# Relative attention with query projections one slot sooner and their bias additions behind the maxima of the slot

### What is the reference?

```python
def _L3_attn_ref(x, gamma, beta, Wq, Wk, Wv, Wr, u_bias, v_bias, Wo, bo, rel_pos_emb):
    ...
    q = heads(xn @ Wq)
    k = heads(xn @ Wk)
    v = heads(xn @ Wv)
    r = (r_emb @ Wr).reshape(2 * L - 1, NUM_HEADS, DEPTH).transpose(1, 0, 2)
    AC = jnp.einsum('bhld,bhmd->bhlm', q + u_bias[None, :, None, :], k)
    BD = jnp.einsum('bhld,hrd->bhlr', q + v_bias[None, :, None, :], r)
    score = (AC + _rel_shift(BD)) / jnp.sqrt(jnp.float32(DEPTH))
    attn = jax.nn.softmax(score, axis=-1)
    out = jnp.einsum('bhlm,bhmd->bhld', attn, v)
    out = out.transpose(0, 2, 1, 3).reshape(B, L, D_MODEL)
    return out @ Wo + bo
```

### What does the change do?

Both query projections of each batch stand one slot sooner (8b - 8 and 8b - 7), so the program begins one slot earlier, and in each slot VectorE takes the maxima before it adds the biases to a query half.

```diff
-    FIRST = -AHEAD - 2
+    FIRST = -AHEAD - 3
...
     for b in range(BATCH):
-        side[b * PER - AHEAD - 2] += [("q", b, 0)]
-        side[b * PER - AHEAD - 1] += [("q", b, 1)]
+        side[b * PER - AHEAD - 3] += [("q", b, 0)]
+        side[b * PER - AHEAD - 2] += [("q", b, 1)]
         side[b * PER - 4] += [("k", b, 0)]
...
                         if n == last_of[b, t] + WL + 1:
                             normal(b, t)
+                if 0 <= n < N:
+                    top(n)
                 for kind, b, j in side[n]:
                     if kind == "q":
                         query(b, j)
-                if 0 <= n < N:
-                    top(n)
```

### What did one profiled run look like?

One profiled execution on the slowest core, in us unless ns is written; L12 is line 12 of the kernel. 1 busy time (PEld: TensorE's weight loads), 2 busy tenths in 40 slices (PEclk: granted clock), 3 DMA queues, 4 the chain that ended last, 5 costly groups with the idle time before them and its releaser, 6 DMA issues. The chain is left out here.

```text
span 3945.1 us, 101870 instructions
## 1 busy us (share of the span) xinstructions
PE 3382.6 (86%) x41304; PEld 1962.6 (50%) x41304; DVE 2243.5 (57%) x3852; ACT 1747.0 (44%) x3405; POOL 1563.6 (40%) x2608
## 2 busy tenths in 40 slices
PE   6999779798897998798799879878987988899798
PEld 3444646455453555455355545535553554445444
DVE  4333447375344774675477467647746764666533
ACT  2222325353244664564366456536644653455322
POOL 0000437072002772675187267618725770233200
PEclk7999889999798999998899999989989999999899
DMA  1111001010001110111111111111111110677422
GB/s 52 59 50 33 2 28 25 19 25 21 1 1 39 32 31 33 34 31 24 38 33 31 34 34 30 26 37 34 31 34 29 31 29 24 222 241 248 145 74 69
DMA packets 114599, 198.91 MB, mean 50 GB/s; under 512 B 20081, under 2 KB 77745, under 8 KB 110897
## 3 DMA queue, kind: packets, MB, share of 16 engines
q1 hardware_dynamic: 111184, 190.53, 16.1%
q10 hardware_dynamic: 2928, 1.61, 0.1%
HBM read 89.44 MB, written 51.51 MB: 36 GB/s over the span
## 5 line engine op out<-in xcount | busy, mean ns | idle before, releaser
L1280 PE MATMUL psum<-s_wqkv,s_hT 128*128 128x512 f32 x1344 | 718.7, 625 | 103.4 <-DVE s_hT L1570 88.7
L1523 POOL TENSOR_TENSOR s_cs<-s_cs,s_sn 128x512 f32<-128x512 f32 x448 | 568.8, 1272 | 319.7 <-DVE s_sn L1598 313.6
L1551 POOL TENSOR_TENSOR s_qn<-s_cs,s_rn 128x512 f32<-128x512 f32 x448 | 457.8, 1044 | 6.3 <-PE psum L1287 4.1
L1319 PE MATMUL psum<-s_kT,s_qT 64*32 64x64 f32 (+1 forms) x13312 | 230.9, 232 | 134.5 <-issue 126.6
L1593 DVE TENSOR_TENSOR s_cs<-psum,s_tab 128x512 f32<-128x512 f32 x448 | 306.5, 684 | 58.0 <-issue 31.7
L1442 ACT ACTIVATE s_sq<-psum 128x512 f32<-128x512 f32 x448 | 267.5, 597 | 161.7 <-PE psum L1280 160.1
L1611 DVE TENSOR_REDUCE s_mx<-psum 128x8 f32<-128x512 f32 (+1 forms) x224 | 171.9, 767 | 258.3 <-PE psum L1319 258.3
L1280 PEld LDWEIGHTS psum<-s_wqkv,s_hT 128*128 128x128 f32 x1344 | 216.6, 199 | 185.5 <-DVE s_hT L1570 95.6
L1598 DVE TENSOR_TENSOR s_sn<-psum,s_tab 128x512 f32<-128x512 f32 x448 | 305.0, 681 | 0.0
L1603 DVE TENSOR_REDUCE s_ss<-s_sq 128x8 f32<-128x512 f32 x448 | 302.8, 676 | 0.0
L273 POOL MEMSET s_ones<- 128x128 f32 x13 | 2.7, 204 | 745.9 <-POOLq L84 745.9
(11 more groups left out here) (379 smaller groups left out, 7001.7 us busy)
## 6 DMA issues: line engine op xcount, KB each, us to landing
rel_d<-s_raw SPq DMA_DIRECT2D x64, 768.0 KB, 4.2
s_vb<-s_va SPq DMA_DIRECT2D x576, 65.0 KB, 2.0
s_rel<-rel_d SPq DMA_DIRECT2D x64, 512.0 KB, 5.3
s_cb<-comb_d SPq DMA_DIRECT2D x18, 1024.0 KB, 6.4
s_wqkv<-in_l_wqkv SPq DMA_DIRECT2D x7, 1536.0 KB, 6.5
s_vb<-s_va SPq DMA_DIRECT2D x48, 130.0 KB, 2.3
s_vb<-s_va SPq DMA_DIRECT2D x192, 32.5 KB, 1.8
s_wo<-in_l_wo SPq DMA_DIRECT2D x7, 512.0 KB, 6.9
```

What stands on the lines that cost most here:

```text
L1280: pe.matmul(psum[:, bank, :], hT[:, b % 2, cols(t, P)], wqkv[:, cols(kind * G + g, BANK)], start=True, stop=True).then_inc(sem(name), 1)
L1319: mm = pe.matmul(psum[W * w:W * w + W, SCORES + e, cols(j, KW)], qT[rows, u % 2, j, cols(w, W)], kT[rows, (u // 2) % 2, j, t * P + W * w:t ...
L1523: pool.tensor_tensor(cs[:, kind, u % 3, :], cs[:, kind, u % 3, :], sn[:, kind, u % 2, :], ALU.add).then_inc(sem(name), 1)
L1551: pool.tensor_tensor(qn[:, kind, u % 2, :].rearrange("p (h d) -> p h d", h=8), cs[:, kind, u % 3, :].rearrange("p (h d) -> p h d", h=8), o ...
```

### How long did it take before?

| what | value |
|---|---|
| time, median of 3 runs | 3948.66 us (3946.6 to 3957.44) |
| the profiled execution's own time | 3946.9 us |
| its span | 3945.1 us |
| mean granted TensorE clock | 0.942 |
| TensorE matmuls busy | 3382.6 us (86%) |
| VectorE busy | 2243.5 us (57%) |
| ScalarE busy | 1747.0 us (44%) |
| GpSimd busy | 1563.6 us (40%) |

### What did the forecast say?

TensorE's chain bounds the slots, with VectorE's reply where both meet in a PSUM bank. Per batch 3.5 us back less about 2.25 us paid leaves 1.3 us, seven times or 9 us: 3939.5 us, range 3930 to 3949 us.

### What happened to the run time?

The kernel needs nearly the same time, 0.47% less.

Over 15 runs of each, the kernel before had a median of 3946.6 us and the changed one 3926.95 us. The ratio of the two is 0.9953, with a 95% interval of 0.9933 to 0.9973: by the ratio 18.5 us less, with 10.7 to 26.4 us in the interval (the two medians lie 19.65 us apart). The forecast was 3939.5 us, with a range that ended at 3930 us.

What follows compares the result with a forecast made beforehand.

Steps and rivals of the forecast that it cites:

- slot 2 of eight loses its side work and gives 3.5 us back: Third slot of each eight: without a query half it takes 3.64 us, where the stretch was 7.16 us, returning 3.5 us.
- slot 0 pays 2.25 us: First slot of each eight takes over a half: 1.1 us projection, 0.55 us turned-output wait, 0.6 us bias wait.
- slot 1 keeps its length: Second slot of each eight still holds a query half, so its length was left as it is.
- the maxima fill VectorE's wait: In query slots VectorE idled until the projection at the slot's end; taking maxima then removes the next slot's late copy.
- late copy of a relative product: After a query slot VectorE adds biases, then takes maxima, so the next slot's copy is late, and TensorE with it.
- the sum is 1.3 us per batch, 9 us in all: Over batches 1 to 7: 3.5 us back less about 2.25 us paid leaves 1.3 us, seven times.
- the start of the 64 slots gains nothing: Where the first batch's queries lie, the order is kept, so no gain.
- slot 0 costs 4 us: Bank's chain of turned output, query half and transposes costs 4 instead of 2.25 us: 3952.5 us; slower by over 0.3%: 0.06.

### Why was the prediction half right and the gain larger than forecast?

The measured outcome: 3926.95 us against 3946.6 us, a ratio of 0.9953 (0.9933 to 0.9973), 18.5 us less. The relative attention runs in 64 slots, eight for a batch. Before, the two halves of a batch's query projection stood in slots 1 and 2 of a group of eight, and now they stand in slots 0 and 1. The main cause of the gain is that TensorE waits less for VectorE around these halves, which the profiles show as 1.5 us per batch of eight slots (43.3 us down to 41.8 us) and 10.5 us in the 64 slots (325.5 us down to 315.0 us), all at the full clock but for one short fall at the start in the changed kernel. With no fall at all the changed slots took 313.8 us, in one pass of a kernel that runs only the attention, so the waits alone are worth up to 11.7 us. A second effect comes on top of it: in the old form TensorE's granted clock fell to its lower level (1.2 instead of 2.4 GHz) around these waits. A second profile of the kernel before took 331.0 us for the same slots, with the clock at half in several places, so 16.0 us more than the changed kernel.

Point by point:

- Forecast: slot 2 of eight loses its side work and gives 3.5 us back. Measured: the step from slot 10 (slot 2 of its eight) to slot 11 went from 7.16 to 3.47 us, 3.69 us back. Right.
- Forecast: slot 0 pays 2.25 us for the projection, the wait for the turned output and the wait for the biases. Measured: 2.15 us (4.78 to 6.93 us). Right, and each of the three terms is in the trace: a projection of 1.13 us, a wait of 0.56 us for ScalarE's copy of the turned output and one of 0.62 us for the biases.
- Forecast: slot 1 keeps its length. Measured: 5.57 and 5.53 us. Right, though what ends the wait behind it changed: the transposes now wait for GpSimd's subtraction as long (0.62 us) as they waited for the biases before.
- Forecast: the maxima fill VectorE's wait, so the late copy of a relative product goes away and isn't merely moved. Measured: right. TensorE's weight loads waited for that copy 21 times in the 64 slots before, 14 times with the whole change, 27 times with the halves one slot sooner but the old order, and 14 times with the new order alone. The three slots from 8 to 11 took 17.51 us before; 17.59 us with the halves sooner but the old order, since the late copy made two of them 0.75 and 0.91 us longer than in the changed kernel; 16.76 us with the order alone; and 15.93 us with both. Hence, at the full clock, the two parts give more together than each for itself: nothing and 0.75 us alone, 1.58 us together.
- Forecast: the sum is 1.3 us per batch, 9 us in all. Measured in the profiled pair: 1.58 us around the halves of a batch, 10.5 us in all. The forecast was slightly low. It also said that the start of the 64 slots gains nothing; between slots 0 and 8 the full clock gave 37.3 us before and 35.0 us in the changed form, 2.3 us, which is 1 us over the share of one batch.
- Forecast, as the way to a slower kernel: slot 0 costs 4 us. It cost 2.15 us.
- Forecast: 3939.5 us, 3930 to 3949 us. Measured: 3926.95 us, outside. Of the 12.6 us between the two, some 2 us are the start: the forecast began from 3948.66 us, the median of 3 runs, and the median of 15 was 3946.6 us. Another 1.5 us is the sum for the slots (9 us forecast, 10.5 us measured). The step that failed is "that leaves 1.3 us per batch, seven times, or 9 us" as the whole of the gain: it priced a waiting TensorE by its waiting time alone, from one profile of the kernel before in whose slots the clock happened never to fall. The term that was missing, and so put at nothing without a reason, is the time at the lower clock. It shows best when only the attention runs, six times in a row: 336.4 us a pass in the old form against 314.8 us in the changed one, 21.6 us, of which 10.9 us is what the old form takes over its 325.5 us at the full clock. In the first eight slots of the first pass the old form ran at a granted clock of 0.74 (45.3 us) where the changed one had 1.00 (35.0 us). The profiled execution of the old form was the slowest of four; by the medians a pass gains 21 us, pauses between the passes included. No run of the changed form had a mean granted clock as low as any of the old: 0.967 to 0.976 against 0.928 to 0.945.

This is the behaviour that the Trainium skill describes in "TensorE: Matmul & The Clock Gate", section "Part 1: The HAM clock gate (the "warmup" mystery)": the array's clock is gated by how busy TensorE has been lately, and the same kernel comes out differently from run to run. The traces agree: the same instructions of the kernel before took 325.5 and 331.0 us in two executions. Two of the waits are those for a bank. The Trainium skill's "PSUM — Partial Sum Buffer", section "PSUM bank collisions raise a hardware error", wants semaphores to guard PSUM by bank (and quarter of the partitions) and not by address. In this kernel one bank serves the transposes and all side work, so each of them waits for the reader of the one before: the transposes wait 0.6 us for the biases in this trace.

Place and order apart, on whole kernels: with the place alone the ratio was 0.9982 (0.9964 to 0.9999), though that part gains nothing at the full clock; with the order alone 0.9973 (0.9960 to 0.9987), about 10.6 us, where its batches save 0.7 us each, 5 us in all. These intervals are too wide to show how the two parts add up on the whole kernel. With six passes in a row the place alone took 11.9 us less than the old form, the order alone 59.1 us and both 125.7 us. The first two had only 2 runs each, on another chip on which the whole kernel before was 0.2% slower (5 us of 2300), so the 11.9 us are not far from nothing. The order alone gives the larger share, and the two together clearly more than their sum.

How much of the 18.5 us of the whole kernel is clock can only be estimated. In 19 runs of the kernel before and 15 of the changed one the time follows the mean granted clock, by some 3 us for each 0.001. An estimate by a straight line through these runs puts the changed kernel 9.1 us (give or take 2.6) below the one before at the same mean clock, the order alone 6.6 us (3.5) below, and the place alone level with it (1.0 us above, give or take 2.8). That is near the 9 us of the forecast, and it leaves about half of the 18.5 us to the clock. The 19 and the 15 runs are of different sets, and the mean clock covers the other sub-layers too, so it is an estimate and no proof.

What stays open: the slots of the kernel before were seen twice (325.5 and 331.0 us), those of the changed kernel once (315.0 us), so 10.5 and 16.0 us are shown in single pairs, and the rest lies within the interval and is not attributed. In the six passes of the old form all 15 falls of the clock behind the first slots began right behind a query half, with the halves one slot sooner but the old order all 20 began one slot sooner too, and in the changed form there were none; that ties the falls to what happens around the halves. What exactly in TensorE's work makes the clock fall there, and at the start of a pass, was not isolated.

### What carries over to other kernels?

Where an engine runs its instructions in order, put one that waits for a late input behind the work that is already ready: moving the maxima into VectorE's idle time is what made the earlier projection worth anything at the full clock (17.59 us for three slots without it, 15.93 us with it, 17.51 us before). Where TensorE waits a microsecond here and there, price the clock as well as the wait: look at several executions, or run the stage alone several times in a row, since one profile may by chance show no loss. Side work whose result the next slot needs at once is a candidate for an earlier place, but count what waits there: here slot 0 paid 2.15 us for it and slot 2 gave 3.69 us back.

### What did the runs show of the hardware?

- Waits around the query halves cost more than themselves. With only the attention, six times in a row, the old form had a mean granted clock of 0.928 and the changed form 0.976 in the profiled executions, over 2321.8 and 2170.8 us, though both run the same 45284 instructions.
- The clock falls although TensorE is never idle for long: just before each of the 15 falls behind the query halves of the old form's six passes, no piece of its idle time was as long as 0.75 us.
- The lower clock can stay while TensorE is busy. In the first pass of the old form the first eight slots ran at a mean of 0.74, and TensorE was busy there 43.74 of 45.30 us; the changed form did as many matmuls in 33.02 us at 1.00.
- TensorE's busy time holds waits. Over the 64 slots it fell from 299.87 to 289.61 us with the same 2666 matmuls.
- The spread of the whole kernel follows the clock. Of 19 runs of the kernel before, the fastest (3925.84 us) had a mean granted clock of 0.946 and the slowest (3954.07 us) 0.937.
